# An attention product one step later in the second softmax of a fused AdaLN block

**Trace summary.** The page is one execution under the profiler, slowest core; times in us unless marked ns, Lnnn a source line. Parts: engine busy times, 40 slices in busy tenths (PEclk is TensorE's granted clock), DMA queues, the critical chain, the costliest instruction groups (busy, mean ns, idle before and its releaser), DMA issues.

```text
span 296.8 us, 4825 instructions
## 1 busy us (share of the span) xinstructions
PE 291.6 (98%) x1720; PEld 258.6 (87%) x1720; DVE 220.3 (74%) x431; ACT 161.6 (54%) x272; POOL 142.7 (48%) x185
## 2 busy tenths in 40 slices
PE   8999999999999999999999999999999999999995
PEld 7898988999988998888888888889998999888885
DVE  4796768787689989778975687697768995946632
ACT  2665766763443448616933686656443445924920
POOL 3435837497776548049033141564263145325523
PEclk9999999999999999999999999999999999999999
DMA  6991163358654000461231023346676200041002
GB/s 210 376 375 33 33 181 103 110 161 255 171 196 141 2 1 2 128 192 35 73 107 35 3 70 116 99 135 157 205 222 188 88 0 4 21 122 53 18 0 73
DMA packets 23864, 33.36 MB, mean 112 GB/s; under 512 B 2464, under 2 KB 19616, under 8 KB 23840
## 3 DMA queue, kind: packets, MB, share of 16 engines
q1 hardware_dynamic: 23840, 33.05, 36.7%
HBM read 18.89 MB, written 13.63 MB: 110 GB/s over the span
## 4 chain that ended last, share of the span: by engine, by line
PE 66%; DVE 14%; ACT 6%; DMA 5%; issue 4%; POOL 2%; SPq 2%; DVEq 0%; ACTq 0%; POOLq 0%
PE a_ps L1411 9%; PE s_ps L210 8%; PE s_ps L212 7%; PE s_ps L211 7%; PE a_ps L210 7%; PE a_ps L212 7%; PE a_ps L211 6%; DVE nmax L956 5%; DMA f32s<-turned 4%; PE a_ps L1410 4%; ACT prob L713 4%; DVE pt_lo L950 3%; DVE t_ps L934 2%; SPq L397 2%; PE s_ps L1188 2%
## 5 line engine op out<-in xcount | busy, mean ns | idle before, releaser
L713 ACT ACTIVATE prob<-s_ps,nmax 128x1024 f32<-128x1024 f32 x32 | 35.7, 1117 | 48.8 <-DVE nmax L956 46.9
L956 DVE TENSOR_REDUCE nmax<-s_ps 128x1 f32<-128x1024 f32 x32 | 38.9, 1215 | 5.9 <-PE s_ps L212 5.9
L698 ACT ACTIVATE pt_hi<-t_ps 128x512 fp32r<-128x512 f32 x60 | 33.8, 598 | 16.3 <-DVE t_ps L934 10.1
L1411 PE MATMUL a_ps<-w_two,pt_hi 128*128 128x512 f32 x120 | 41.7, 396 | 0.0
L950 DVE TENSOR_TENSOR pt_lo<-t_ps,pt_hi 128x512 fp32r<-128x512 f32 x60 | 38.5, 683 | 2.6 <-ACT pt_hi L698 2.0
L210 PE MATMUL s_ps<-k_hi,q_hi 128*128 128x512 f32 x96 | 37.8, 394 | 0.0
L212 PE MATMUL s_ps<-k_hi,q_lo 128*128 128x512 f32 x96 | 37.5, 391 | 0.0
L211 PE MATMUL s_ps<-k_lo,q_hi 128*128 128x512 f32 x96 | 37.5, 391 | 0.0
L210 PE MATMUL a_ps<-v_hi,pt_hi 128*128 128x256 f32 x128 | 36.4, 285 | 0.6 <-DVE pt_lo L950 0.5
L212 PE MATMUL a_ps<-v_hi,pt_lo 128*128 128x256 f32 x128 | 35.8, 280 | 0.0
L211 PE MATMUL a_ps<-v_lo,pt_hi 128*128 128x256 f32 x128 | 35.7, 279 | 0.0
(11 more groups left out here) (179 smaller groups left out, 750.6 us busy)
## 6 DMA issues: line engine op xcount, KB each, us to landing
turned<-prob SPq DMA_DIRECT2D x72, 128.0 KB, 2.4
f32s<-turned SPq DMA_DIRECT2D x16, 512.0 KB, 3.7
xn<-turned SPq DMA_DIRECT2D x6, 512.0 KB, 3.2
w_raw<-w_t SPq DMA_DIRECT2D x2, 1024.0 KB, 12.2
turned<-xn SPq DMA_DIRECT2D x16, 128.0 KB, 2.4
out<-x_all SPq DMA_DIRECT2D x16, 128.0 KB, 1.7
x_all<-x SPq DMA_DIRECT2D x3, 512.0 KB, 9.5
wmod_raw<-wmod SPq DMA_DIRECT2D x1, 1024.0 KB, 8.9
```

The source lines that it names most:

```text
L698: A(pt_hi[:, (u // 2) % 2, 4 * g:4 * g + 4, (u % 2) * P:(u % 2 + 1) * P], p_bank(b, u, g)[:, :].rearrange("p (t n) -> p t n", n=P), ACT.Co ...
L713: A(dst, src, ACT.Exp, bias=nmax[:, u:u + 1], accum_out=rsum[:, u:u + 1]).then_inc(exp_ready, 1)
L956: V.tensor_reduce(nmax[:, u:u + 1], s_ps[u % 2][:, :], AX.X, ALU.max, negate=True).then_inc(nmax_ready, 1)
L1411: last = M(o[:, :].rearrange("p (v n) -> p v n", v=2), gt_hi[:, c, n], w2_two[:, :, c, :], start=c == 0, stop=c == HC - 1)
```

**Old kernel.**

- time, median of 3 (lowest, highest): 299.49 us (298.82, 300.33)
- the profiled execution: its own time, span: 298.67 us, 296.8 us
- granted TensorE clock, mean: 0.999
- PE busy: 291.6 us, 98%
- DVE busy: 220.3 us, 74%
- ACT, POOL busy: 161.6 us (54%), 142.7 us (48%)
- row maximum L956, mean of one (DVE): 1215 ns
- exponential L713, mean of one (ACT): 1117 ns
- high part of half a tile L698, mean of one (ACT): 598 ns
- low part of half a tile L950, mean of one (DVE): 683 ns
- residual L535, mean of one (POOL): 742 ns
- all that PE itself waited for by the waits view: 1.2 us at the start, 0.5 us for the low part L950

**Computes.**

```python
# B=2 batches, S=1024 tokens, E=256, H=1024, everything f32
h = layernorm(x) * (1 + ca) + sa
Q, K, V = split(h @ w_attn + b_attn)
base    = softmax(Q[:, :, :128] @ K[:, :, :128].T * 0.25)        # first softmax
cam     = tanh((base @ V[:, :, :128]) * gate) @ K[:, :, :128].T * (0.25 * lw)
final   = softmax(Q @ K.T * 0.25 + cam)                          # second softmax
x = x + ga * ((final @ V) @ w_proj + b_proj)
h = layernorm(x) * (1 + cb) + sb                                 # second statistics
x = x + gb * (gelu(h @ w1.T + b1) @ w2.T + b2)
```

**Change tried.** From step 12 on, and no longer from step 11 on, each step has an `attend`, of unit `s - 4` in place of `s - 3`. The two products 6 and 7 that are left behind the loop stand one ahead of the two norm transposes and one behind them. Gated outputs, residuals and tile statistics move back a step with the products; DVE's statistics of tile 3 stand behind the low parts of unit 14, and its norm behind the low parts of unit 15. POOL's `inv_std(b, 2)` moves behind its step 15, and four residuals stand behind that.

```diff
 # GpSimd
-                    if s == UNITS - 1:
-                        inv_std(b, 2)
                     if s >= 10:
                         attn_const(b, s - 10)
-                    if s >= 11:
-                        attn_residual(b, s - 11)
+                    if s >= 12:
+                        attn_residual(b, s - 12)
                 attn_const(b, 6)
-                attn_residual(b, 5)
+                inv_std(b, 2)
                 attn_const(b, 7)
-                attn_residual(b, 6)
-                attn_residual(b, 7)
+                for i in range(4, T):
+                    attn_residual(b, i)
 # VectorE
                     if s == UNITS:
-                        attn_gated(b, s - T - 4)
-                        tile_stats(b, TH - 1)
+                        attn_gated(b, TH - 1)
                     if s >= 2 and not (s - 2 < T and by_dma(b, s - 2)):
                         prob_low(b, s - 2)
...
                     if s == UNITS:
+                        tile_stats(b, TH - 1)
                         row_recip(b, s - 1)
-                    if s == UNITS:
+                    if s == UNITS + 1:
                         norm_apply(b, 2)
-                    if s >= T + 3 and s != UNITS - 1:
-                        attn_gated(b, s - T - 3)
+                    if s >= T + 4 and s != UNITS - 1:
+                        attn_gated(b, s - T - 4)
...
-                    if UNITS - TH <= s < UNITS - 1:
-                        tile_stats(b, s - UNITS + TH)
+                    if UNITS - TH < s < UNITS:
+                        tile_stats(b, s - UNITS + TH - 1)
+                attn_gated(b, T - 2)
                 h_split(b, 4)
                 h_split(b, 5)
                 attn_gated(b, T - 1)
 # TensorE
-                    if s >= T + 3:
-                        attend(b, s - T - 3)
+                    if s >= T + 4:
+                        attend(b, s - T - 4)
+                attend(b, T - 2)
                 h_transpose(b, 4)
                 h_transpose(b, 5)
                 attend(b, T - 1)
```

**Outcome.** Slower: a run takes 1.3% more time than it did.

The changed kernel takes 302.92 us (median of 4, 302.12 to 305.25), the kernel before 299.15 us on the same chip (median of 4, 298.71 to 300.33): a ratio of 1.0132, 95% interval 1.0069 to 1.0196. The profiled execution took 302.9 us, its span is 301.1 us, 4.3 us over that of before.

A forecast was written before the change was run, and what follows sets the result against it. PE was taken to bound the kernel; 299.5 + 1.8 (batch 0) + 0.9 (batch 1), both losses at the norm transposes, made 302.2 us, less some for DVE steps fitting idle time: 301.8 us, range 299.5 to 303.2.

The forecast's parts named there:

- only the 0.51 us wait of PE for a low part can be paid back: First softmax, batch 0: PE's one wait there, for a probability tile's low part, goes; 0.51 us is the only possible gain.
- PE reaches the last transpose near 99.7: End of second softmax, batch 0: PE comes near 99.7 us, the exponential ends near 100.6, PE waits about 1 us.
- the last maximum move up by 0.5 us: DVE, end of second softmax: DVE is full, so the last row maximum moves up only about 0.5 us, ending near 99.3.
- In batch 1 only the later norm costs, 0.9 us: Second norm, batch 1: starts near 243.7 in place of 241.53, ends near 246.1; PE loses about 0.9 us.
- must wait for the norm transposes until 108.7: Second norm, batch 0: PE's products end about 107.6, norm transposes wait until 108.7, against 106.93 before: 1.8 us later.
- The residual of tile 3 behind the weight split: POOL, batch 0: tile 3's residual follows the last weight split (ended 101.97) and an addition, and ends near 103.0 us.
- strongest way to no slowdown: Norm ready while PE is in product 6, both batches; only the 0.51 us wait goes: 299.0 us; chance within 0.5%: 0.33.

**Why it was slower, and where the prediction missed.**

**The main cause.** The changed kernel is slower because PE comes too early to the PE transpose of the last probability unit and stands there. One value product (2.8 to 2.9 us) was moved from ahead of that transpose to behind it, and PE lost its small stops upstream (about 0.6 us in batch 0, 0.4 us in batch 1), so PE is ready for it at 99.3 us and not at 103.06; but the exponential that the transpose needs ends at 101.3, where it ended at 101.1 before, since the row maximum ahead of it hangs on DVE. PE waits 1.94 us by the profile in batch 0 and 2.29 us in batch 1 (2.1 and 2.4 us from the time that its next matmul could have started). With the last row maximum and its exponential moved ahead in the changed kernel, and PE's order left as it is, both waits went and the ratio to the kernel before went from 1.0132 to 0.9958. With the last products put back to their old places and only the earlier ones delayed, the ratio was 1.0018. The early maximum is not simply good by itself: in the kernel before it gave 1.0048.

**What made it larger.** Two things add to that wait. First, TensorE's granted clock fell to 0.50 behind the first wait, and the transpose took 1.62 us from its start to the next product (0.79 before) and the next product 3.73 us (2.8 before): 1.7 us. With the wait filled by matmuls that nobody reads, the clock stayed at 1.00 and the ratio was 1.0077. Second, the probabilities of most units make a round trip through DRAM, and the earlier scores bring the write of unit 12 out while the read-back of unit 10 has not landed; it then lands late, and unit 13 and DVE behind it: in batch 1 DVE waited 2.22 us for unit 13, and the last maximum came 1.06 us later, counted from the last product of the first softmax (28.69 us behind it and not 27.63). With that one write held until unit 10 was back, PE's waits fell to 0.60 and 1.31 us, the clock stayed up in eight of ten executions, and the ratio was 1.0039. With the last products in their old places the same hold took the ratio from 1.0018 to 0.9974. So the new place of the last products costs 1.1% without the hold and 0.65% with it, more than the early write either way (0.9% and 0.4%).

**Step by step.**

- *No engine gets less work, and only the 0.51 us wait of PE for a low part can be paid back.* It went, as forecast. With the products delayed in the loop alone, batch 0's stretch was 1.0 us shorter, a little more than that wait.
- *PE reaches the last transpose near 99.7, the exponential ends near 100.6, PE waits about 1 us.* The place was right, the size was not. PE came at 99.3, the exponential ended at 101.3, and PE stood for 2.1 us. The prediction let the last maximum move up by 0.5 us; it moved back by 0.2 us (98.87 and 98.67), as DVE waited longer for the round trips (6.2 us in this part of batch 0, 3.4 us before). Nor was this wait a term of the sum: it was to be hidden in the later wait for the norm.
- *In batch 1 only the later norm costs, 0.9 us.* This step failed. The wait for the exponential was left out of batch 1: its slack there (PE at 241.67, the exponential done at 239.7) was not set against the product that goes and the small stops upstream that go too. It was 2.29 us, and the stretch grew by 1.86 us. The norm cost nothing: it was ready at 249.4, PE came at 249.68. (By the prediction's own times it would have cost 0.8 us and not 0.9: 246.1 against 245.38 for the transposes before.)
- *In batch 0 PE has its products done at 107.6 and must wait for the norm transposes until 108.7, 1.8 us later than before.* This step failed. The norm started at 106.16, as forecast (106.0), and took 1.82 us instead of 2.6, with POOL at work for 1.0 us beside it and not 2.2; PE, held up earlier, came at 109.55 and waited for nothing. (The prediction's own times for the wait, the transpose and two products add up to about 107.3, not 107.6; its sum does not hang on this.) The residual of tile 3 behind the weight split made DVE wait 0.42 us, but no time of the kernel. The chain was close all the same: with the wait filled and the clock up, the norm ended at 107.98 and PE came at 108.09, so that a norm of 2.6 us would have held PE by about 0.7 us (an estimate from these numbers). A delay ahead on PE's path hides one behind it; the prediction let the later one count, and the earlier one was the larger.
- *Nothing was said of the clock.* It is the missing term, 1.7 us. Without it, batch 0 would have lost about 1.0 us of its 2.7 by this trace; with the wait filled it lost 1.4 us.

The forecast of 301.8 us, 2.3 us over the 299.5 it started from, had the direction, and came out lower than the 3.8 us measured. That it came so near is in good part luck. Both terms of its sum, 1.8 us and 0.9 us, were waits in front of the norm transposes, and neither came; what was paid in their place was the wait for the exponential, twice as long as forecast in batch 0 and not forecast at all in batch 1, and the clock. Its strongest way to no slowdown, the norm ready while PE is still in its products, did come true for the norm, in both batches, and the kernel was slower all the same: the norm was not what held it.

**What stays open.** Why the early write lands late is not shown by these runs; they show only that it does. Unit 12 could be read back 4.0 us after the last piece of its write was issued (224.01 to 228.03, batch 1 of the changed kernel), 2.4 us after it before the change. Being ahead of the landing does not suffice: in batch 0 of the kernel before, the write went out 0.8 us ahead of it and was ready 2.3 us after its last piece. The Trainium skill, "DMA: Bandwidth & Descriptors", section "Queues, rings and completion order", says that a DMA engine's increment of the semaphore lands only after every earlier write of that engine, across its queues. By that, a write behind reads in flight would be told late. The trace agrees with that order of events (the write went out 1.1 us ahead of the landing of unit 10 in batch 1) but does not separate it from shared bandwidth. Whether holding the write would help the kernel before as well was not run. The clock fell, by its mean, in one of 26 executions of the kernel before too (0.994, 301.89 us against a median of 298.71), and why it stayed up behind the longer wait of batch 1 is open. How the 1.0132 splits has no single answer either, since each part makes the next one larger: taking away the late exponential gives back 1.7%, the early write 0.9%, the idleness that lowers the clock 0.55%.

**What to carry to other kernels.**

When work moves from ahead of a wait to behind it, compare, for every wait that it passes and in every repetition of the loop, when the engine will arrive and when its input will be there; the work moved (2.8 us here) minus the slack of before (1.9 us) is the first estimate of the new idle time. It was too low here (0.9 us against 2.1 and 2.4), since PE also lost its small stops and the input came later. Do not add waits along one engine's path: the first one gives slack to the next. The remedy may be an order change on the engine that feeds the wait: with the last maximum pulled ahead, the same PE order was 0.4% faster than the original, and that same pull alone cost 0.5%.

**What the runs showed of the hardware.**

- TensorE's clock fell to 0.50 behind a wait of 1.94 us, where the kernel before had 1.00 in the same stretch, and stayed at 1.00 behind one of 2.29 us in batch 1 of the same trace. Time lost in the slow stretch: 1.7 us, nearly as much as the wait itself. All four executions of the changed kernel show the lower mean clock (0.994).
- Eight matmuls that compute nothing, put into such a wait in each batch, kept the clock at 1.00 there and took a kernel from a ratio of 1.0132 to 1.0077.
- A write of 512 KB issued 1.7 us later (219.78 and 218.08) was ready to be read 0.3 us earlier (224.17 and 224.49), when the later issue let another transfer land first.
- The same four 128x256 operations of the norm on DVE took 2.62, 2.35 and 1.82 us with POOL at work for 2.2, 1.6 and 1.0 us beside them, and 1.38 us with POOL idle. No run changes POOL's work alone.
